# A depthwise convolution on other partitions: 16 frequencies by 8 rows, with a halo copied by DMA

**Trace summary.** The page is one execution under the profiler, slowest core; times in us unless marked ns, Lnnn a source line. Parts: engine busy times, 40 slices in busy tenths (PEclk is TensorE's granted clock), DMA queues, the critical chain, the costliest instruction groups (busy, mean ns, idle before and its releaser), DMA issues.

```text
span 767.2 us, 14529 instructions
## 1 busy us (share of the span) xinstructions
PE 721.9 (94%) x3339; PEld 443.1 (58%) x3339; DVE 617.2 (80%) x1062; ACT 494.7 (64%) x835; POOL 175.4 (23%) x107
## 2 busy tenths in 40 slices
PE   6789999989999989999999989999999998699995
PEld 6688888878888854444444434444344443356553
DVE  5875899999982467888888868888788787698887
ACT  5416666344444468777777757777677775387885
POOL 0000000000000002232232222322232325108995
PEclk9989999999999999999999999999999999599999
DMA  9795665645666622366566555656565666865997
GB/s 378 257 379 153 160 165 152 163 125 162 162 165 162 162 66 69 98 145 137 135 146 139 135 121 133 142 138 137 121 153 130 144 141 135 203 281 204 415 419 304
DMA packets 188218, 136.85 MB, mean 178 GB/s; under 512 B 146320, under 2 KB 146448, under 8 KB 186896
## 3 DMA queue, kind: packets, MB, share of 16 engines
q1 hardware_dynamic: 188176, 136.41, 62.9%
HBM read 102.57 MB, written 33.80 MB: 178 GB/s over the span
## 4 chain that ended last, share of the span: by engine, by line
PE 75%; DVE 14%; SPq 4%; issue 4%; DMA 2%; ACT 1%; DVEq 0%; ACTq 0%
PE bank_h L1206 17%; PE bank_h L1247 15%; PE bank_o L1279 15%; PE bank_h L1330 10%; PE bank_w L1272 8%; DVE arena L758 8%; PE bank_y L1237 4%; PE bank_t L1229 3%; SPq L374 2%; PE bank_w L1175 1%; DVE field L820 1%; DVE bank_h L1098 1%; DMA field<-in_xa 1%; DVE field L821 1%; SPq L363 1%
## 5 line engine op out<-in xcount | busy, mean ns | idle before, releaser
L541 POOL TENSOR_TENSOR arena<-t_var,half 128x8 f32<-128x8 f32 x64 | 105.6, 1650 | 543.9 <-DVE t_var L963 543.9
L1206 PE MATMUL bank_h<-field,arena 128*128 (+1 forms) x1024 | 222.5, 378 | 4.9 <-ACT arena L604 3.7
L1206 PEld LDWEIGHTS bank_h<-field,arena 128*128 128x128 f32 x1024 | 192.2, 188 | 34.3 <-issue 6.1
L658 ACT ACTIVATE arena<-bank_h,b_all 128x1024 f32<-128x1024 f32 x128 | 136.4, 1132 | 0.0
L601 ACT ACTIVATE field<-bank_h,dwb 128x256 f32 (+1 forms) x128 | 61.1, 477 | 110.4 <-PE bank_h L1206 108.0
L1247 PE MATMUL bank_h<-y_t,w_c 64*128 64x512 f32 x512 | 127.4, 616 | 0.8 <-ACT arena L658 0.8
L1279 PE MATMUL bank_o<-arena,w_s 128*64 128x512 f32 x512 | 124.0, 605 | 0.0
L758 DVE TENSOR_TENSOR arena<-arena 128x1024 f32<-128x1024 f32 (+5 forms) x95 | 86.7, 912 | 10.1 <-ACT arena L587 8.2
L1098 DVE SCALAR_TENSOR_TENSOR bank_h<-field,bn,bank_h 128x256 f32<-128x256 f32 (+1 forms) x188 | 77.3, 459 | 13.2 <-PE bank_h L1330 10.9
L1279 PEld LDWEIGHTS bank_o<-arena,w_s 128*64 128x64 f32 x512 | 31.1, 136 | 84.4 <-issue 84.4
L1024 DVE SCALAR_TENSOR_TENSOR arena<-bank_o,cols,arena 128x512 f32<-128x512 f32 x64 | 48.0, 750 | 37.4 <-PE bank_o L1279 36.3
(11 more groups left out here) (120 smaller groups left out, 765.0 us busy)
## 6 DMA issues: line engine op xcount, KB each, us to landing
arena<-in_taps SPq DMA_DIRECT2D x256, 137.0 KB, 2.9
arena<-in_x_blocks SPq DMA_DIRECT2D x64, 256.0 KB, 2.7
t_dram<-arena SPq DMA_DIRECT2D x64, 256.0 KB, 3.7
arena<-t_dram SPq DMA_DIRECT2D x32, 512.0 KB, 6.2
out<-arena SPq DMA_DIRECT2D x32, 512.0 KB, 7.1
arena<-r_dram SPq DMA_DIRECT2D x120, 128.0 KB, 2.9
field<-in_xa SPq DMA_DIRECT2D x6, 2080.0 KB, 15.9
field<-in_xa SPq DMA_DIRECT2D x4, 1040.0 KB, 8.0
```

The costliest lines, as they stand in the source:

```text
L541: pool.tensor_tensor(r, t_var[:, (k - 5) % 4, :].rearrange("p (t g) -> p t g", g=2), half[:].rearrange("p (t g) -> p t g", g=2), ALU.pow). ...
L658: nc.scalar.activation(hidden[:, kk % 2, q, :], bank_h[q][:], ACT.Gelu_apprx_tanh, bias=b1_all[:, q:q + 1]).then_inc(gelu_done, 1)
L1206: last = pe.matmul(conv_out[j], tap_ring[:, j, s * TAP_STEP:s * TAP_STEP + P], shifted(s)[:, 2 * m:2 * m + 2, c, 0:ROWS2], start=(s == 0), ...
```

**Timings so far.**

- time, median of 3 runs: 766.0 us (765.45 to 769.89)
- the profiled execution: 768.99 us, span 767.2 us
- TensorE (PE) busy: 721.9 us, 94%
- VectorE (DVE) busy: 617.2 us, 80%
- ScalarE (ACT) busy: 494.7 us, 64%
- GpSimd (POOL) busy: 175.4 us, 23%
- convolution, matmuls of L1206: 222.5 us
- first block's scale (L947) begins at: 268.9 us
- DMA packets: 188218, of which 146320 under 512 B
- granted TensorE clock, mean: 0.98

**Task.**

```python
def _L0_conv_ref(x, dw_w, dw_b, ln_g, ln_b, w1, b1, w2, b2, ls):
    y = jax.lax.conv_general_dilated(x, dw_w, window_strides=(1, 1), padding=[(3, 3), (3, 3)],
                                     feature_group_count=64, dimension_numbers=('NCHW', 'OIHW', 'NCHW'))
    y = jnp.transpose(y + dw_b[None, :, None, None], (0, 2, 3, 1))
    mu = jnp.mean(y, axis=-1, keepdims=True)
    var = jnp.mean(jnp.square(y - mu), axis=-1, keepdims=True)
    y = (y - mu) * jax.lax.rsqrt(var + 1e-5) * ln_g + ln_b
    h = jax.nn.gelu(jnp.einsum('btfc,hc->btfh', y, w1) + b1)
    y = (jnp.einsum('btfh,ch->btfc', h, w2) + b2) * ls
    return jnp.transpose(y, (0, 3, 1, 2))

x = x + _L0_conv_ref(_ln_c(x), ...)   # _ln_c: mean and variance over the channels
t = _to_tokens(x)                     # then per row of F*T tokens:
t = t + _L0_ffn_ref(_ln_t(t), ...)    # W, a batch norm, and the scan y = sigmoid(wx_t + y @ V.T)
```

**Change tried.** The 128 partitions now stand for 16 frequencies by 8 rows. The columns of a channel are 4 strips of frequencies by 33 groups of 8 rows, the last a padding group shared with the next strip. The 7 rows that a tap reaches lie in two groups, so two products over all partitions (one per shift) cover the taps within a strip. The three frequencies beyond each side of a strip belong to partitions of another frequency: DMA copies them, for both shifts, into a tile `halo` of 96 partitions, and a third product adds them. The left halo is copied by SyncE's queue and the right one by GpSimd's, four copies each per four channels, into one of two buffers. A copy moves 24 partitions by 4 channels, 98 numbers each. The matrix of taps of a channel is 384 columns instead of 548. The small loads of weights move to GpSimd, the loads of the second pair's input to ScalarE's queue.

Squares of x are summed in pieces of 8 channels, four of them ahead of the first convolution sums. In the first pair `sum_conv` adds only the squares; the sums of the values are made by `sum_first_conv` during the second pair. The factors of the second normalization lie in spare columns of `field`. The scan steps over 16 frequencies of 2 strips in each chain, and the intermediate store to DRAM writes runs of 256 numbers instead of 32. The cut diff:

```diff
-SLOT = ROWS2 + 2
+R_IN, F_IN = 8, 16
+R_OUT, F_OUT = T // R_IN, F // F_IN
+STRIP = R_OUT + 1
+SLOT = F_OUT * STRIP
 REGION = C * SLOT
-COLS = ROWS2 + 1
...
+HALO_F = K // 2
+HALO = 2 * 2 * HALO_F * R_IN
+HALO_RUN = (F_OUT - 1) * STRIP - 1
+TAP_COLS = 3 * P
...
+EARLY_SQUARES = 20
...
+        def halo_copy(eng, side, shift, m, b, i, k):
+
+            source = (F_IN - HALO_F) * R_IN if side == 0 else 0
+            to = (2 * side + shift) * HALO_F * R_IN
+            to_at, at = (STRIP, shift) if side == 0 else (0, STRIP + shift)
+            return eng.dma_start(halo[to:to + HALO_F * R_IN, k, b, :, to_at:to_at + HALO_RUN],
+                                 inner[source:source + HALO_F * R_IN, 2 * m + b, bass.ds(i, TAP_RING), at:at + HALO_RUN])
...
-                for e in range(2):
-                    sp.dma_start(tap_ring[e * F:(e + 1) * F, slot, :], tap_windows[c, e]).then_inc(taps_in[slot], 16)
+                sp.dma_start(tap_ring[:, slot, :], taps[c]).then_inc(taps_in[slot], 16)
...
+            def load_halo(m, i, k):
+
+                first = i + m * C
+                sp.wait_ge(normed1, first + TAP_RING)
+                if past(first, CONV_TURN):
+                    sp.wait_ge(conv_done, first - TAP_RING)
+                for shift in range(2):
+                    for b in range(2):
+                        halo_copy(sp, 0, shift, m, b, i, k).then_inc(halo_in[k], 16)
+
...
-                m, t2 = block_cols(n)
                 if piece == 0:
                     sp.wait_ge(t_collected, n + C_BLOCKS)
-                e, s, part = piece // 4, piece // 2 % 2, piece % 2
-                k_at = part * STRETCH // 2
-                at = e * F + s * STRETCH + k_at
-                sp.dma_start(t_rows[m * 2 + e, s, :, k_at:k_at + STRETCH // 2, bass.ds(t2, C_ROWS)],
-                             collected[:, half, at:at + STRETCH // 2, :]).then_inc(t_stored[half], 16)
+                k_at = half * F_IN + 2 * piece
+                at = 2 * R_IN * piece
+                sp.dma_start(t_dram[k_at:k_at + 2, :, bass.ds(chain_col(n), ROWS_COLS)].rearrange("k p q -> p k q"),
+                             collected[:, half, at:at + 2 * R_IN, :].rearrange("p (k x) q -> p k (x q)", k=2)
+                             ).then_inc(t_stored[half], 16)
...
+            pool.wait_ge(halo_zeroed, 1)
+
+            def load_halo(m, i, k):
+
+                first = i + m * C
+                pool.wait_ge(normed1, first + TAP_RING)
+                if past(first, CONV_TURN):
+                    pool.wait_ge(conv_done, first - TAP_RING)
+                for shift in range(2):
+                    for b in range(2):
+                        halo_copy(pool, 1, shift, m, b, i, k).then_inc(right_in[k], 16)
+
+            load_halo(0, 0, 0)
+            load_halo(0, TAP_RING, 1)
+            with rolled(pool, CONV_TURN, C, CONV_TURN) as i:
+                load_halo(0, i, 0)
+                load_halo(0, i + TAP_RING, 1)
+            with rolled(pool, 0, C, CONV_TURN) as i:
+                load_halo(1, i, 0)
+                load_halo(1, i + TAP_RING, 1)
             def blocks(u, k):
...
+                if n == 2 * PIECES - 4:
+                    act.wait_ge(x_in[3], 16)
+                    for b in range(2, B):
+                        for h in range(2):
+                            load_x(act, b, h * HALF, HALF, x_in[2 * b + h])
...
+                if g_squares(m, g):
+                    for i in (0, CONV_RING):
+                        keep_ring(m, g, half, i)
+                        square_x(*divmod(EARLY_SQUARES + 2 * g + i // CONV_RING, PIECES))
+                    return
...
-                link(add(sq[:, 0:8], sq[:, 0:8], sq[:, 8:16]))
-                if piece:
-                    link(add(sq[:, 0:4], sq[:, 0:4], sq[:, 4:8]))
-                    add(square_acc, square_acc, sq[:, 0:4]).then_inc(square_summed, 1)
+                if piece == 1:
+                    add(square_acc, square_at(n - 1), square_at(n)).then_inc(square_summed, 2)
                 else:
-                    add(square_acc, sq[:, 0:4], sq[:, 4:8]).then_inc(square_summed, 1)
+                    add(square_acc, square_acc, square_at(n)).then_inc(square_summed, 1)
...
+                kinds = (0, 1) if m else (1,)
...
+            def sum_first_conv(g):
+
+                kept = inner[:, 0:2, g * GROUP:(g + 1) * GROUP, 0:ROWS2].rearrange("p b c t -> p c b t")
+                acc = y_acc.rearrange("p c (b t) -> p c b t", b=2)
+                if g == 0:
+                    link(add(acc, kept[:, 0:QUAD], kept[:, QUAD:GROUP]))
+                else:
+                    link(add(acc, acc, kept[:, 0:QUAD]))
+                    link(add(acc, acc, kept[:, QUAD:GROUP]))
...
+            for n in range(2 * PIECES, EARLY_SQUARES):
+                sum_x2(*divmod(n, PIECES))
             scale_weights()
-            sum_conv(0, 0)
-            norm_x(0, 3)
-            sum_x2(2, 0)
-            sum_x2(2, 1)
-            sum_conv(0, 1)
-            norm_x(0, 4)
-            sum_x2(2, 2)
-            sum_x2(2, 3)
-            sum_conv(0, 2)
-            norm_x(0, 5)
-            sum_x(2)
-            sum_conv(0, 3)
-            norm_x(0, 6)
-            sum_x2(3, 0)
-            sum_x2(3, 1)
-            sum_conv(0, 4)
-            norm_x(0, 7)
-            sum_x2(3, 2)
-            sum_x2(3, 3)
-            sum_conv(0, 5)
+            for g in range(6):
+                sum_conv(0, g)
+                if g + 3 < GROUPS:
+                    norm_x(0, g + 3)
+                for n in range(EARLY_SQUARES + 2 * g, EARLY_SQUARES + 2 * g + 2):
+                    sum_x2(*divmod(n, PIECES))
+                if g == 3:
+                    sum_x(2)
...
+            sum_first_conv(0)
             norm_x(1, 3)
             sum_conv(1, 0)
             centre_weights()
+            sum_first_conv(1)
             norm_x(1, 4)
             sum_conv(1, 1)
-            inverse(2, r_conv[:, 0, :])
+            sum_first_conv(2)
             norm_x(1, 5)
+            sum_first_conv(3)
+            sum_conv(1, 2)
             norm_x(1, 6)
-            sum_conv(1, 2)
+            sum_first_conv(4)
+            sum_conv(1, 3)
             norm_x(1, 7)
+            sum_first_conv(5)
+            sum_conv(1, 4)
+            sum_first_conv(6)
+            sum_first_conv(7)
+            total(sums[:, 0, :], y_acc)
+            conv_variance(0, x_chunk.rearrange("p c q -> p (c q)")[:, 2 * 2 * ROWS2:3 * 2 * ROWS2])
             dve.wait_ge(normed1, NP * C)
             dve.memset(t_r, 0.0).then_inc(r_zeroed, 1)
-            for g in range(3, GROUPS - 1):
-                sum_conv(1, g)
+            sum_conv(1, 5)
+            inverse(2, r_slots[:, 0])
+            sum_conv(1, 6)
...
-            def conv(m, i, first):
+            add_x(1, lambda c: inner[:, 1, c + HALF, 0:COLS], HALF - LOAD, False, True)
+
+            def conv(m, i, group, first=False):
                 pe.wait_ge(normed1, i + (m * C + TAP_RING))
+                pe.wait_ge(halo_in[group], (i + m * C) // CONV_TURN * 64 + 64)
+                pe.wait_ge(right_in[group], (i + m * C) // CONV_TURN * 64 + 64)
                 for j in range(TAP_RING):
                     c = i + j
                     k = i + (m * C + j)
-                    pe.wait_ge(taps_in[j], (k // TAP_RING) * 32 + 32)
+                    pe.wait_ge(taps_in[j], (k // TAP_RING) * 16 + 16)
                     if not first:
                         pe.wait_ge(conv_kept, k - CONV_RING + 1)
-                    for s in range(ROW_SHIFTS):
-                        last = pe.matmul(conv_out[j], tap_ring[:, j, s * TAP_STEP:s * TAP_STEP + P], shifted(s)[:, 2 * m:2 * m + 2, c, 0:ROWS2],
-                                         start=(s == 0), stop=(s == ROW_SHIFTS - 1))
-                    last.then_inc(conv_done, 1)
-
-            conv(0, 0, True)
-            with rolled(pe, TAP_RING, C, TAP_RING) as i:
-                conv(0, i, False)
+                    for shift in range(2):
+                        pe.matmul(conv_out[j], tap_ring[:, j, shift * P:(shift + 1) * P],
+                                  strips[:, 2 * m:2 * m + 2, c, :, shift:shift + R_OUT], start=(shift == 0), stop=False)
+                    pe.matmul(conv_out[j], tap_ring[0:HALO, j, 2 * P:3 * P], halo_strips[:, group, :, j, :, 0:R_OUT],
+                              start=False, stop=True).then_inc(conv_done, 1)
+
+            pe.wait_ge(halo_zeroed, 1)
+            conv(0, 0, 0, True)
+            conv(0, TAP_RING, 1)
+            pe.wait_ge(x_in[4], 16)
+            add_x(2, lambda c: inner[:, 2, c, 0:COLS], HALF, True, True)
+            with rolled(pe, CONV_TURN, C, CONV_TURN) as i:
+                conv(0, i, 0)
+                conv(0, i + TAP_RING, 1)
```

More of the change, by code:

```diff
@@ L39 @@
 HALF = C // 2
-SQUARES = C // 4
+LOAD = C // 4
+LOADS = C // LOAD
+SQUARES = 8
 PIECES = C // SQUARES
+EARLY_SQUARES = 20
 CHUNK = 8
@@ L222, in build @@
```

(126 more changed lines are left out.)

278 lines of the change are left out of this document (156 added, 122 removed).

**Outcome.** The edit cost 2.1% of the run time.

The kernel after takes 783.4 us (median of 4 runs, 777.3 to 787.1) against 765.7 us before; the ratio is 1.0207, with a 95% interval of 1.0136 to 1.0277. The profiled execution is one of the longer ones (787.1 us, span 785.3), so differences read from its trace are some us larger than that of the medians.

A forecast was written before the change was run, and what follows sets the result against it. TensorE was taken to bound the convolution before the change, and VectorE to become that stage's bound after it. The sum was 766 - 28 (slack won) + 7 (halo copies) = 745 us, range 726 to 770 us.

The forecast's parts named there:

- Three products cost three quarters of four: Convolution on TensorE: a channel takes 1.30 us instead of 1.74, 167 us for all channels, 55.6 us less.
- The copies cost 7 us: Convolution: TensorE's waits for halo copies show at the first group and where normalization is just in time, 7 us lost.
- 28 us of VectorE's slack won: Convolution stage: early squares and put-off sums fill VectorE's 35.4 us of idle time, winning some 28 us.
- The way to a slower kernel: Convolution: GpSimd's right-halo issue at 2 us a copy adds 35 us, about 800 us; slower by over 1% had 0.16.
- Blocks, scan and output unchanged: Behind the convolution: blocks and scan keep widths and counts, shorter store transfers are off any path; no term in the sum.

**Why the prediction was wrong.**

The forecast was 745 us in a range of 726 to 770, from a sum of 28 us won in the convolution and 7 us lost to the halo copies. The kernel takes 783.4 us, 1.0207 times the time before. The main cause of the loss is the halo copies: the changed kernel with all its copies and the waits for them left out takes 761.7 us, 0.9932 of the time before, and its convolution stage ends 28.7 us sooner in the trace than with them. As a term of the forecast's sum the copies cost (1.0207 - 0.9932) x 766, some 21 us and not 7, and the rest of the change won some 5 us and not 28. Both terms failed: with 21 us for the copies but 28 won the kernel would take 759 us, with 7 for the copies but 5 won 768.

**Three products cost three quarters of four: right where nothing disturbs them.** In undisturbed stretches a channel takes 1.30 us, as forecast, against 1.74 before. The third product over 96 partitions and the shorter runs of columns cost nothing extra there.

**The copies cost 7 us: this step failed.** It took a copy as a latency that shows now and then, and left out of the sum what the issuing queues need for four channels, beside TensorE's 5.2 us. The first group of four channels alone cost nearly the 7 us: its first product starts at 54.6 us, and at 47.8 without copies. After that, four left copies keep SyncE's queue for 3.66 us and stand in program order ahead of the tap loads, so the taps go out late: TensorE waited 34.9 us in 17 waits for taps, where it waited 1.3 us before. With the left copies alone left out no wait for taps was left and the stage ended 23.2 us sooner. With the taps loaded by ScalarE instead, past the copies, their waits fell to 8.1 us and the stage ended 15.1 us sooner, though the kernel's 776.7 us against 783.4 are not clear of the spread. With all copies issued by GpSimd the kernel took 793.3 us: eight issues take 4.86 us, the landing makes that 7.3, and waits of 43.1 us for copies replaced those for taps, so that the stage ended 2.1 us later (the other 7.9 us of the longer span lie behind it, for which no run shows the reason). Two buffers of four channels can't hide that behind 5.2 us of convolution. On moving issues between queues the Trainium skill says, in "Perfetto Trace Analysis", section DMA Optimizations, that balancing DMAs across the engines that can issue them may help where generating descriptors is the bottleneck. In this case moving all copies to one other queue did not help (793.3 us), and moving the taps away from the copies helped in the trace.

**The clock was left out of the sum.** Behind its waits TensorE ran at 1.2 instead of 2.4 GHz (four records in 2.07 us instead of 1.03), and the granted clock was 0.77 to 0.91 in eight of the twelve 20 us windows from 50 to 290 us, where the kernel before had 1.00 in every one. Of the 241.0 us from the first product to the last, 40.5 are waits and some 22 to 26 are this. The copies are not the only reason: without any copies the mean clock of that stretch was still 0.92, and the products took 183.3 us, 16.9 more than 128 channels at 1.30 us. With copies they took 192.1, so 8.8 us of the 28.7 are longer products; 6.8 are the late first product and the rest waits. The Trainium skill's "TensorE: Matmul & The Clock Gate", section Part 1: The HAM clock gate, gives the same two levels, and the trace agrees.

**28 us of VectorE's slack won: too large by 17 us in the stage and by some 23 in the time.** Without any copies the stage ended 10.9 us sooner than before, not 28, and the part behind it took 502.4 us in that trace instead of 498.3, for which no run shows the reason. The trace splits the stage: the factors that normalize the first pair of images came 6.2 us later (43.2 us against 37.0), from there to the second pair's factors it took 11.0 us less (108.8 against 119.8), and from those to the first block's scale 6.1 us less (106.0 against 112.1). VectorE was busier in the second pair, as forecast (68.08 of 70 us, against 66.73 before), but the order of ScalarE's program held the stage up at two places. In the first pair nothing was full: ScalarE waited 23.2 us for VectorE to add up the squares of the input, whose buffers are a ring, and the other two engines waited for ScalarE. At the end of the second pair ScalarE waited 11.7 us for the first pair's sums, which the change puts off, with banks of the convolution undrained behind it, and TensorE waited 9.1 us for a bank. That these two waits hold the stage is read from the waits; no run changed either. Nor did a run settle the later start: with the second pair's input loaded by SyncE again, tried on the kernel whose copies GpSimd issues, the factors came 1.8 us sooner and the kernel took 802.9 us, so the move of those loads explains about 1.8 of the 6.2 us.

**The way to a slower kernel was looked for at the wrong queue.** It was priced as GpSimd needing 2 us for each right copy, a figure from no row. GpSimd needs 0.58 us, SyncE 0.80 us for a copy of the same shape. The form of that argument, issue plus landing plus convolution over two buffers, goes part of the way for SyncE: (3.66 + 2.5 + 5.2) / 2 is 5.7 us for four channels, an estimate, where the trace has 7.5 on average (241.0 over 32 groups); the taps behind the copies and the clock come on top. The right copies are not free either: with them alone left out the kernel took 774.8 us, 1.0084 of the time before (1.0053 to 1.0115), with waits for taps as long as ever (33.4 us) and 12.2 us less in the products (179.9 against 192.1), at a mean clock of 0.96 instead of 0.91. Why the clock fell less is open.

**Blocks, scan and output unchanged: right.** From the first block's scale to the end it was 498.3 us before and 498.6 after, though packets under 512 B fell from 146320 to 28016. The small packets had not been on a path.

**What to carry to other kernels.**

Before trading products for copies, add up for one turn of the loop what each queue must issue, in program order, and the landing behind it, and set it beside the turn of the engine that is to become faster: here 3.66 us of copies and 2.05 us of taps on one queue, 5.7 us together, against a turn of 5.2 us. A queue that was no bound at the old pace can be one at the new pace. The issues don't become fewer on another queue: with all copies on GpSimd the waits were about as long and had another name (43.1 us for copies, where they were 40.5 in all), with the taps on ScalarE they became shorter. More buffers would be the next thing to try; no run here has them. A wait of TensorE costs more than its length, since the work behind it may run at half the clock. And work that is put off to fill one engine's slack can hold up another engine, whose program waits for its result ahead of more urgent work, as ScalarE did here for 11.7 us.

**What the runs showed of the hardware.**

The issue of a copy within SBUF of 24 partitions by 4 runs of 392 bytes took SyncE 0.80 us (median 806 ns of 128), more than twice the 0.33 us of a tap load of 128 partitions by 1536 bytes, five times as many bytes; GpSimd needed 0.58 us for the same shape of copy. A copy landed 2.5 us after its issue by GpSimd. While the last of 8.65 MB of input was being loaded SyncE's copies were slower to issue: the first eight, from 47.4 us, took it 8.40 us, and TensorE began at 54.6 us; without copies it began at 47.8. The Trainium skill's "DMA: Bandwidth & Descriptors", section Anatomy of one DMA — SWDGE (gpsimd) path, has a fixed 2.0 us and 436 GB/s; for 36.8 KB that is an estimate of 2.1 us. The trace's 2.5 us is 0.4 us more, with the DMA engines busy for 0.51 of the stretch.
